# Dense attention: divisions, slope, bias and the last normalisations moved between engines

### What does this kernel compute?

```python
x = layernorm(x + L0(x, ...))          # an edge stage and a node stage, not touched
# L1, the graph attention, over 103125 edges, 3125 nodes, D = 128:
e = leaky_relu(h_att[src] @ a1 + h_att[dst] @ a2, 0.2)
exp_e = jnp.exp(e - jnp.max(e))
denom = segment_sum(exp_e, dst)
alpha = exp_e / (denom[dst] + 1e-09)
h_msg = features @ W1_w + W1_b
h_neigh = segment_sum(h_msg[src] * alpha, dst)
sum_h = features + h_neigh
prod_h = features * h_neigh
y = leaky_relu(sum_h + prod_h @ W2_w + W2_b, 0.2)
x = layernorm(x + y)
```

### What does the change do?

The division by the sums goes from `average` on VectorE to `divided` on ScalarE. `s2_slope` is made by ScalarE in the node stage, and `s1_back` a few instructions earlier. The output bias is a column that is added in `mix`, where a row had been multiplied in by TensorE; `output` starts with the products before the totals are there. `turn` moves from after unit 1 to after unit 2, `mix` and `output` from after unit 2 to after unit 3, `finish_rows` from after unit 0 to after unit 1, and `slope` from unit 4 to unit 0 of the next chunk. The square root, the normalisation and so the stores come in three parts: chunks 0 to 2, chunk 3, chunk 4.

```diff
-        b2 = sb("b2", [1, D])
+        b2 = sb("b2", [P, 1])
...
+                act.wait_ge(s2_done, NC)
+                nc.scalar.activation(s2_slope[:], s2_b, ACT.Copy, scale=SLOPE)
...
+            PARTS = [slice(0, NC - 2), slice(NC - 2, NC - 1), slice(NC - 1, NC)]
...
+                def divided(c):
+                    act.wait_ge(inv_done, c + 1)
+                    need(act, nt_mm, c)
+                    for b in range(CB):
+                        ins = nc.scalar.activation(neigh[:, b, :], num(c, b, D), ACT.Copy, scale=inv[:, b:b + 1])
+                    ins.then_inc(neigh_done, 1)
+
+                def deviation(k):
+                    act.wait_ge(var_done, PARTS[k].stop)
+                    r = rows_of(k)
+                    nc.scalar.activation(ln_std[0:Q, r], ln_var[0:Q, r], ACT.Sqrt).then_inc(std_done, 1)
+
                 for n, (c, h) in enumerate(UNITS):
                     act.wait_ge(z_done, n + 1)
                     for k in range(HG):
                         e = nc.scalar.activation(wgt[:, n % 3, :, k, :], wgt[:, n % 3, :, k, :], ACT.Exp,
                                                  bias=s1_less[:, h * HG + k:h * HG + k + 1])
                     e.then_inc(e_done, 1)
-                    if c and h == 4:
-                        slope(c - 1)
+                    if c and h == 2:
+                        divided(c - 1)
+                    if c >= 2 and h == 0:
+                        slope(c - 2)
+                slope(NC - 2)
+                deviation(0)
+                deviation(1)
+                divided(NC - 1)
                 slope(NC - 1)
-                act.wait_ge(var_done, NC)
-                nc.scalar.activation(ln_std[0:Q, :], ln_var[0:Q, :], ACT.Sqrt).then_inc(std_done, 1)
+                deviation(2)
 
             @block.vector
             def _(dve):
...
                         ins = nc.vector.tensor_scalar(denom[:, k * 3:k * 3 + n], dens, 1e-9, None, ALU.add)
                     ins.then_inc(den_done, 1)
                     dve.wait_ge(den_done, c + 1)
+                    need(dve, neigh_done, c)
                     nc.vector.reciprocal(inv[:], denom[:]).then_inc(inv_done, 1)
-                    dve.wait_ge(inv_done, c + 1)
-                    need(dve, nt_mm, c)
-                    for b in range(CB):
-                        ins = nc.vector.tensor_scalar(neigh[:, b, :], num(c, b, D), inv[:, b:b + 1], None, ALU.mult)
-                    ins.then_inc(neigh_done, 1)
 
                 def mix(c):
 
...
                     need(dve, y_mm, c)
                     x = x1_t[:, c * CQ:(c + 1) * CQ].rearrange("p (b n) -> p b n", n=Q)
                     nc.vector.tensor_tensor(prod[:].rearrange("p (b n) -> p b n", n=Q), slots(ps_v_flat, P, Q), x,
-                                            ALU.mult)
-                    nc.vector.tensor_tensor(total[:].rearrange("p (b n) -> p b n", n=Q), slots(ps_v_flat, P, Q), x,
-                                            ALU.add).then_inc(mix_done, 1)
+                                            ALU.mult).then_inc(mix_done, 1)
+                    nc.vector.scalar_tensor_tensor(total[:].rearrange("p (b n) -> p b n", n=Q), slots(ps_v_flat, P, Q),
+                                                   b2[:, 0:1], x, ALU.add, ALU.add).then_inc(mix_done, 1)
 
                 def finish_rows(c):
 
...
                                             x1[0:Q, c * CB:(c + 1) * CB, :], ALU.add).then_inc(y_done, 1)
                     dve.wait_ge(y_done, c + 1)
                     stats(dve, y, st, mv, c, stat_done, aggr_done).then_inc(var_done, 1)
+
+                def normal(k):
+
+                    dve.wait_ge(std_done, k + 1)
+                    r = rows_of(k)
+                    nc.vector.reciprocal(ln_rstd[0:Q, r], ln_std[0:Q, r]).then_inc(rstd_done, 1)
+                    dve.wait_ge(rstd_done, k + 1)
+                    for c in range(PARTS[k].start, PARTS[k].stop):
+                        for b in range(c * CB, (c + 1) * CB):
+                            ins = nc.vector.tensor_scalar(y[:, b, :], y[:, b, :], ln_mean[0:Q, b:b + 1],
+                                                          ln_rstd[0:Q, b:b + 1], ALU.subtract, ALU.mult)
+                        ins.then_inc(norm_done, 1)
 
                 def bend(n):
 
...
                             s2_b[:, c * CQ:(c + 1) * CQ].rearrange("p (t n) -> p t n", n=Q), ALU.add, ALU.max)
                     ins.then_inc(z_done, 1)
 
-                nc.vector.tensor_scalar(s2_slope[:], s2_b, SLOPE, None, ALU.mult).then_inc(sloped_s2, 1)
-                dve.wait_ge(sloped_s2, 1)
                 bend(0)
                 for n, (c, h) in enumerate(UNITS):
                     if n + 1 < len(UNITS):
...
                                                    ALU.min, ALU.mult).then_inc(w_done, 1)
                     if c and h == 1:
                         average(c - 1)
-                    if c and h == 2:
+                    if c and h == 3:
                         mix(c - 1)
-                    if c >= 2 and h == 0:
+                    if c >= 2 and h == 1:
                         finish_rows(c - 2)
+                finish_rows(NC - 2)
                 average(NC - 1)
-                finish_rows(NC - 2)
+                normal(0)
                 mix(NC - 1)
+                normal(1)
                 finish_rows(NC - 1)
-                dve.wait_ge(std_done, 1)
-                nc.vector.reciprocal(ln_rstd[0:Q, :], ln_std[0:Q, :]).then_inc(rstd_done, 1)
-                dve.wait_ge(rstd_done, 1)
-                for c in range(NC):
-                    for b in range(CB):
-                        k = c * CB + b
-                        ins = nc.vector.tensor_scalar(y[:, k, :], y[:, k, :], ln_mean[0:Q, k:k + 1],
-                                                      ln_rstd[0:Q, k:k + 1], ALU.subtract, ALU.mult)
-                    ins.then_inc(norm_done, 1)
+                normal(2)
 
             @block.tensor
             def _(pe):
                 def turn(c):
 
                     pe.wait_ge(neigh_done, c + 1)
-                    need(pe, mix_done, c)
+                    need(pe, mix_done, c * 2)
                     for b in range(CB):
                         mm = nc.tensor.matmul(ps_v_flat[:, b * P:b * P + Q], neigh[:, b, :], ident[0:Q, 0:Q], start=True,
                                               stop=True)
...
 
                 def output(c):
 
-                    pe.wait_ge(mix_done, c + 1)
+                    pe.wait_ge(mix_done, c * 2 + 1)
                     need(pe, steep_done, c)
                     for b in range(CB):
-                        o = ps_d_flat[0:Q, b * P:(b + 1) * P]
-                        nc.tensor.matmul(o, prod[:, b * Q:(b + 1) * Q], w2[:], start=True, stop=False)
-                        nc.tensor.matmul(o, total[:, b * Q:(b + 1) * Q], ident[:], start=False, stop=False)
-                        mm = nc.tensor.matmul(o, ones_row[:, 0:Q], b2[:], start=False, stop=True)
+                        nc.tensor.matmul(ps_d_flat[0:Q, b * P:(b + 1) * P], prod[:, b * Q:(b + 1) * Q], w2[:],
+                                         start=b % 4 == 0, stop=False, skip_group_check=True)
+                    pe.wait_ge(mix_done, c * 2 + 2)
+                    for b in range(CB):
+                        mm = nc.tensor.matmul(ps_d_flat[0:Q, b * P:(b + 1) * P], total[:, b * Q:(b + 1) * Q], ident[:],
+                                              start=False, stop=True, skip_group_check=True)
                     mm.then_inc(y_mm, 1)
 
                 for n, (c, h) in enumerate(UNITS):
...
                                                   start=h == 0 and k == 0 and b % 3 == 0, stop=h == HB - 1 and k == HG - 1,
                                                   skip_group_check=True)
                     mm.then_inc(a_used, 1)
-                    if c and h == 1:
+                    if c and h == 2:
                         turn(c - 1)
-                    if c and h == 2:
+                    if c and h == 3:
                         output(c - 1)
                 turn(NC - 1)
                 output(NC - 1)
```

More of the change, by code:

```diff
@@ L473, in build @@
                 (watt_t[:], a["watt_t"]), (batt[:], col(a["L1_gnn_Watt_b"])), (att2[:], a["att2"]),
-                (w2[:], a["L1_gnn_W2_w"]), (b2[:], row(a["L1_gnn_W2_b"])),
+                (w2[:], a["L1_gnn_W2_w"]), (b2[:], col(a["L1_gnn_W2_b"])),
             ]
@@ L1848, in build @@
         msg_sb = loan[:, QN:QN + NB * MR].rearrange("p (b m) -> p b m", m=MR)
+        s2_slope = sb("s2_slope", [P, QN])
         neg_gmax = sb("neg_gmax", [P, 1])
@@ L2128, in _ @@
                 link(nc.vector.tensor_reduce(cand_max[:], cand[:], AX, ALU.max))
+                nc.vector.tensor_scalar(s1_back[:], msg_sb[:, :, MR - 1], SLOPE - 1.0, None, ALU.mult)
                 dve.wait_ge(turned, 1)
@@ L2135, in _ @@
```

(6 more changed lines are left out.)

### What did one profiled run look like?

The page is one execution under the profiler, slowest core; times in us unless marked ns, Lnnn a source line. Parts: engine busy times, 40 slices in busy tenths (PEclk is TensorE's granted clock), DMA queues, the critical chain, the costliest instruction groups (busy, mean ns, idle before and its releaser), DMA issues. The chain is left out here.

```text
span 1652.8 us, 28131 instructions
## 1 busy us (share of the span) xinstructions
PE 1261.9 (76%) x9078; PEld 1012.5 (61%) x9169; DVE 1314.1 (80%) x2350; ACT 910.8 (55%) x2151; POOL 901.1 (55%) x845
## 2 busy tenths in 40 slices
PE   7877766878987788896799888897655730788884
PEld 5544544567775566784677777776654620788773
DVE  5688765478986778796789989896654899999994
ACT  1456654767877766687677777686303100544430
POOL 4177777777777777787777777777701000000000
PEclk9688887999998999898999999999877755899996
DMA  6233322577764779657887697779547301755531
GB/s 212 68 88 88 114 76 74 137 214 213 211 206 144 215 201 264 186 155 208 249 214 213 189 263 221 202 228 253 146 128 200 87 0 50 255 204 178 176 118 39
DMA packets 246200, 276.32 MB, mean 167 GB/s; under 512 B 34963, under 2 KB 193971, under 8 KB 242712
## 3 DMA queue, kind: packets, MB, share of 16 engines
q1 hardware_dynamic: 196802, 183.59, 37.8%
q10 hardware_dynamic: 23382, 37.35, 10.0%
q0 software_dynamic: 25856, 53.42, 9.8%
HBM read 163.07 MB, written 111.20 MB: 166 GB/s over the span
## 5 line engine op out<-in xcount | busy, mean ns | idle before, releaser
L1792 POOL DMA_INDIRECT edge_rows<-x_rows,pos x808 | 873.2, 1081 | 293.7 <-issue 224.3
L1169 PEld LDWEIGHTS ps_d<-back_one,back 128*128 128x128 f32 x2070 | 271.9, 206 | 83.2 <-issue 48.0
L1169 PE MATMUL ps_d<-back_one,back 128*128 128x128 f32 x2070 | 277.7, 291 | 30.8 <-DVE back_one L1473 30.8
L1332 ACT ACTIVATE h_edge<-ps_wh,w_col 128x128 f32<-128x128 f32 x808 | 229.8, 367 | 108.7 <-PE ps_wh L1125 102.7
L1445 DVE TENSOR_TENSOR x_rows<-ps_wh,h_edge 128x512 f32<-128x512 f32 x202 | 138.6, 686 | 173.0 <-DMA edge_rows<-x_rows,pos 106.2
L1118 PE MATMUL ps_v<-f_t,wf 128*128 128x512 f32 x404 | 236.3, 670 | 5.8 <-issue 5.8
L968 PE MATMUL ps_wh<-yard 128*128 128x150 bf16 x1575 | 143.9, 239 | 123.3 <-DVE yard L958 91.3
L1132 PE MATMUL ps_wh<-wf,filt 128*128 128x128 f32 x1616 | 237.3, 292 | 1.0 <-DVE filt L1441 0.9
L968 PEld LDWEIGHTS ps_wh<-yard 128*128 128x128 bf16 x1575 | 113.7, 102 | 171.6 <-DVE yard L958 126.0
L1132 PEld LDWEIGHTS ps_wh<-wf,filt 128*128 128x128 f32 x1616 | 208.1, 201 | 2.8 <-DVE filt L1441 2.8
L1473 DVE TENSOR_TENSOR back_one<-back_lo,iota_f 128x384 f32<-128x384 f32 (+6 forms) x309 | 186.2, 603 | 6.9
(11 more groups left out here) (310 smaller groups left out, 1544.1 us busy)
## 6 DMA issues: line engine op xcount, KB each, us to landing
c_tab<-yard SPq DMA_DIRECT2D x25, 1575.0 KB
c_in<-c_tab SPq DMA_DIRECT2D x25, 1575.0 KB, 6.6
dst_bc<-dst ACTq DMA_DIRECT2D x99, 252.0 KB
back<-edge_rows SPq DMA_DIRECT2D x42, 516.0 KB
edge_rows<-x_rows,pos POOLq DMA_INDIRECT x808
back<-edge_rows SPq DMA_DIRECT2D x50, 258.0 KB
back<-edge_rows SPq DMA_DIRECT2D x55, 193.5 KB
m_tab<-yard SPq DMA_DIRECT2D x25, 393.8 KB
```

Of the source, the lines that this page charges most:

```text
L1169: mm = nc.tensor.matmul(acc(m, c), back[:, n % BR, k0 + t, 0:D], back_one[:, m % 2, o + t, :], start=t == 0, stop=t == k1 - k0 - 1, skip_g ...
L1332: copy = nc.scalar.activation(h_edge[:, j, q, :], ps_wh[:, bank, 1, q * D:(q + 1) * D], ACT.Copy, scale=w_col[:, t(q)])
L1792: return pool.indirect_dma_start(table[s], bass.IndirectOffsetOnAxis(places_here, 0), rows, None)
```

### How fast was the old version?

| | us |
|---|---|
| time, median of 3 (lowest to highest) | 1656.62 (1649.34 to 1656.65) |
| profiled execution, its time | 1654.75 |
| its span | 1652.8 |
| the dense stage in the span | from about 1398 to 1652.8 |
| stretch 1526 to 1570 (one chunk): VectorE / TensorE / ScalarE busy | 42.98 / 37.30 / 19.13 |
| one unit: five bends, five exponents, one product | 4.01, 3.69, 3.43 |
| last chunk's output: 30 matmuls, from and to | 1625.72 to 1635.16 |
| row finishing of a chunk, from and to (first chunk in the stretch) | 1532.44 to 1535.88 |

### What happened to the run time?

Change in run time: -1.2%.

The changed kernel took 1639.39 us, the median of 6 runs (1635.09 to 1642.74), against 1656.63 us (median of 6) for the kernel before: a measured ratio of 0.9882, with a 95% interval of 0.9860 to 0.9904 (the two medians alone give 0.9896). Its profiled execution took 1635.67 us, with a span of 1633.8.

The account below looks back on a forecast made before the run. The prediction took VectorE to bound the dense stage and the stretch behind the last sums to give most. It summed 1.8 (start), 1 (loop) and 10 (end) to about 13 us less: 1643 us, range 1634 to 1651.

Parts of the forecast that it names:

- VectorE is the limit inside a chunk: Dense stage: VectorE busy 42.98 of 44.00 us, so work leaving it inside a chunk shortens the chunk unless VectorE then waits.
- The slope at the start gives about 1.8 us: Start of the dense stage: 1.80 us of sloping leaves VectorE for ScalarE, idle there, so about 1.8 us go.
- A new wait of about 2.4 us at the mix in chunks 2 to 4: Loop: TensorE idles roughly 5.5 us, unit 2 and turn take 9.8, VectorE returns after 7.4; the wait eats 2 us gained.
- The loop gives about 1 us net: Chunk loop: gains from division and turn are eaten in chunks 2 to 4; only chunk 1 keeps 1.6 us.
- The last output loses a third of its matmuls, about 3 us: End of the kernel: the last output drops a third of its 30 matmuls, about 3 us, and starts before the total.
- The end gives 10 us: From the last sums to the span's end: 33.9 us become about 24, so 10 less.
- Twenty of the 25 normalisations and the store move beside other work: End: 20 of 25 normalisations, 6.49 us in one row, and four fifths of the store leave the final stretch.

### Why was the prediction right, and which terms were too small?

The forecast was 1643 us, 13 us less; measured were 1639.4 us, 17.2 less, and in the profiled executions the dense stage fell from 254.7 to 237.8 us, by 17.0. **The main cause is the end of the kernel: 11.9 of these 17.0 us lie behind the last sums (behind the first instruction that reads the sums of the fifth and last chunk), which had 33.9 us behind them and now have 22.0.** By the two traces, 5.5 of the 11.9 are gained from the start of the last normalisation on (12.7 us before, 7.2 after), 4.8 in the last output (9.4, 4.7), 1.5 between the sums and that output (6.8, 5.3), and the rest between output and normalisation. Parts of the change were also put back one at a time, and the stretch behind the last sums then grew by 5.3 us for the output bias as a one-row matmul in every block, by 5.0 for all normalisations at the end, and by 1.4 for the division on VectorE: 11.7 of the 11.9. **The largest single part of the whole stage is the output bias, which no longer stands as a one-row matmul between full ones: with that put back alone, the stage grew by 9.3 us,** 3.9 of them ahead of the last sums. Some 0.9 of the 9.3 are its later start and the order of the blocks, since with those alone the stage grew by 0.9.

These lengths come from one profiled execution each. The ratios over all executions put the four put-back runs in the same order, but only the one with the bias row stands clear of the changed kernel: 0.9946 (0.9922 to 0.9970) against 0.9882 (0.9860 to 0.9904). The intervals of the division (0.9876 to 0.9940), the normalisations (0.9878 to 0.9934) and the row finishing (0.9817 to 0.9887) overlap with its interval; for these the traces decide.

Two waits of VectorE in the kernel before, ahead of a bend in chunk 0 and one in chunk 1, on which one of the points below rests:

```profile
1419.28 4.02 DVE L2272 SCALAR_TENSOR_TENSOR wgt<-s_slope,s_back,loan 128x630 f32<-128x630 f32 x5 [0.81 <-PE ps_wh L2338]
...
1481.41 4.02 DVE L2272 SCALAR_TENSOR_TENSOR wgt<-s_slope,s_back,loan 128x630 f32<-128x630 f32 x5 [0.59 <-PE ps_wh L2338]
```

Point by point:

- *VectorE is the limit inside a chunk.* Right, with a limit. With the division alone back on it the stage grew by 6.0 us, but unevenly: 2.9 in chunk 1, where the mix began to wait, 1.8 in chunks 2 to 4 together, where a wait was there to take it up, and 1.4 at the end.
- *The slope at the start gives about 1.8 us.* Right: the first product comes 1.84 us earlier.
- *A new wait of about 2.4 us at the mix in chunks 2 to 4 eats what the division gives there.* Right, in size and cause. The waits of the mix for the turned chunk were 2.38, 2.50 and 2.55 us; while VectorE did the average and the row finishing behind unit 1, TensorE was idle 5.3 us, and it then took 8.45 to 8.62 us for a unit that takes 5.77 after 1.5 us idle. In one such stretch of 8.62 us the mean granted clock (the share of TensorE's full speed, 2.4 GHz) was 0.66, and in the next, without an idle time ahead of it, 1.00: part of that unit ran at 1.2 and the rest at 2.4 GHz. With the row finishing alone moved back behind unit 0, the waits vanished and the stage fell to 231.6 us, 6.2 under the changed kernel.
- *The loop gives about 1 us net.* Too low by 2.2: from the first product to the last sums 3.2 us were gained. Chunks 2 and 3 came out as forecast, at 0.6 us worse together, but chunk 0 gained 0.75, chunk 1 2.1 where 1.6 was forecast, and the last chunk up to its sums 1.0 instead of a small loss. In chunks 0 and 1 the kernel before had made the bends wait 0.81 and 0.59 us for TensorE to free a buffer, and both waits are gone; the forecast counted neither. Up to half of the first may be chance: in the other runs, which do the same in chunk 0 as the changed kernel, that wait was between nothing and 0.43 us. The second came back, at 0.59 us, with the bias row alone put back in every block, so it hung on the output's length. The last chunk ends with TensorE, whose last-but-one output fell from 5.1 to 2.2 us; the forecast had put this output at nothing.
- *The last output loses a third of its matmuls, about 3 us.* This term was mis-sized. It fell from 9.44 to 4.68 us, at half clock in both kernels (granted 0.50). The third is ten of 30 passes (each fp32 matmul shows as two), and ten full passes at that pace, 0.43 us for two, are 2.2 us; the other 2.6 go to the nine changes between full and one-row matmuls, about 0.3 us each. At full clock a change cost about 0.2 us. With the five rows put together behind the full matmuls, the last-but-one output took 3.6 us, against 5.1 with a row in every block and 2.2 with none, and the stage was only 2.7 us over the changed kernel's, with part of that last output at the full clock again (granted 0.68). The half clock makes the term larger: the last-but-one output, at full clock in both kernels, fell by 2.9 us.
- *The end gives 10 us.* Measured 11.9; the 1.8 us by which the output fell further than forecast are most of the difference.
- *Twenty of the 25 normalisations and the store move beside other work.* Right for the normalisations: with them in one part at the end again the stretch behind the last sums grew by 5.0 us, and 6.5 us of VectorE stood behind the last statistics. The store gave next to nothing: from the last normalised row to the end of the span it took 6.2 us before and 5.8 after.

The parts nearly add up over the stage: bias 9.3, division 6.0, normalisation 5.5 (0.5 of it ahead of the last sums, where its edit changes nothing), slope 1.8, less 6.2 for the place of the row finishing, make 16.4 of the 17.0 us. This sum is an estimate: it takes the parts not to act on each other, though the division and the row finishing share one wait. By it the change gains over 22 us and gives 6 of them back itself. The new places of `turn`, `mix`, `output` and `slope`, and of the row finishing of chunk 3, were not put back alone.

What happens at a change between full and one-row matmuls can be read from the weight loads: with a row in every block, the load of a full matmul behind another begins 0.11 us ahead of its matmul, and the load at a change begins with it, at most 0.01 us ahead. Why it cannot begin earlier no run shows. The Trainium skill, "TensorEngine Tiling (Array Packing)", section Tiling Modes, says under its key properties that "Mode switching requires drain". The runs agree with a cost for each change between 128-row and 1-row matmuls; that the one-row matmul runs in another tiling mode is what no run here shows.

The Trainium skill, "TensorE: Matmul & The Clock Gate", section LDWEIGHTS (loading the stationary operand), says that a weight load's time goes by its columns and not by the rows contracted. The runs agree: with the five rows put together, their ten weight loads took 1.17 us, and ten of full matmuls 1.18. The ten passes took 1.29 us where ten full ones took 1.10, so the bias row cost about as much of TensorE's time as a full product.

What stays open: how the slow unit's length follows from the idle time ahead of it. With the division on VectorE, TensorE idled 6.7 us and then took 7.4 to 8.0 us, less than the 8.5 after 5.3 us; after 4.95 us a unit took 8.2 to 8.7 us in the kernel before, and in two chunks only 7.2 and 7.4 us with the row finishing back behind unit 0. No run varied the idle time alone.

### To carry to other kernels

Look at what stands behind the last accumulation first: there a microsecond off the chain that ends last is a microsecond of the total (the output's 4.8 us came out in full), while in the loop work taken from the limiting engine may only make room for a wait (2.4 to 2.6 us here). Put two pieces of the limiting engine's work behind different units rather than behind the same one, so that TensorE is never idle long just ahead of the matmuls that someone waits for. And a bias as a one-row matmul is dear when it stands between full ones; add it in a vector instruction that runs anyway (0.86 us here, 0.80 without it), or put the rows together.

### What did the runs show that was not expected?

A change between a full and a one-row fp32 matmul cost about 0.2 us at the full clock (the six passes of a block 1.04 us instead of 0.66, with two changes) and about 0.3 us at half (1.87 instead of 1.29). Alternating products and totals, both full, cost nothing: 20 passes took 2.20 us in either order.

ScalarE divided five 126x128 blocks out of PSUM in 1.40 us, VectorE in 1.38: this division costs the same on either engine, so here only the load of the two decides.
